# Adjacency attention with a layer norm: scales taken by stretch, so that scores begin on the first 1024 rows

## The chip, the cores and the metric

The kernel runs on one core of a Trainium2 chip. Its metric is the device time of one execution in microseconds (us), the median over the runs.

## The reference

x is 8192 x 128 and ks is 8192 x 128, both fp32; adj is 8192 x 8192 int32, mostly zeros (a sparse adjacency).

```python
def reference(x, adj, ks):
    scores = jnp.einsum('nd,md->nm', x, ks)
    scores = jax.nn.leaky_relu(scores, negative_slope=0.2)
    scores = jnp.where(adj > 0, scores, -9e15)
    attn = jax.nn.softmax(scores, axis=1)
    h = x + jnp.einsum('nm,md->nd', attn, ks)
    m = jnp.mean(h, axis=-1, keepdims=True)
    v = jnp.var(h, axis=-1, keepdims=True)
    return (h - m) / jnp.sqrt(v + 1e-5)
```

## The kernel before

The rows of x are taken in 32 blocks of 256 (BLOCKS, BLOCK), the 8192 rows of ks in 64 tiles of 128, four tiles to a group: 16 groups to a block (GROUPS), 512 in all. Every engine runs through the same list of slots (SLOTS); in slot s it does what is due for group s and, with fixed delays, for earlier groups. Each engine takes its instructions in the order of the program, and semaphores tie the engines together.

For group g of block b the path is as follows. TensorE computes scores transposed (rows of ks on the partitions) in PSUM, from fp16 pairs high + low of both operands, three matmuls per tile (`score`, L618 to L620), in one of two score buffers, so score(g) waits for mask(g - 2). ScalarE applies the leaky slope and takes the scales off (`bend`, L397, with the factor `shrink`). VectorE negates and masks with adj into a ring of 24 buffers in SBUF (`mask`, L525) and keeps the running minimum (`least`, L540). After the 16th group the minimum of each column is found (`columns` L545, `turn` L627, `lowest` L561, `spread` L637, and `spread` on ScalarE, L421, which copies it to SBUF as `floor`). It is then subtracted from the group (`gap`, 19 slots behind, split between VectorE, L556, and GpSimd, L318), ScalarE takes the exponential (L403, 21 slots behind) and copies part of the tiles to fp16 (`high_part`, L410, 22 behind), GpSimd computes the fp16 rest (`low_part`, L323, 22 behind), and TensorE adds up the weighted rows (`weigh`, L652 to L668, 23 behind): one or two tiles of a group in fp32 against `k_rows`, the others in fp16 pairs against `k_parts`. In slot 38 of a block VectorE divides and adds x (`finish`, L569 to L577); the norm follows on GpSimd and ScalarE.

Ahead of the slots stands the preparation that the change is about. fp16 pairs need x and ks scaled by powers of two, taken from the largest magnitude. The kernel loads the whole of ks_t (8 pieces of 1024 columns, 512 KB each, in ring buffers 8 to 15) and the whole of x_t (8 such pieces, in ring buffers 16 to 23). VectorE bounds the pieces of ks_t (L465), GpSimd takes the maximum over the partitions (`partition_all_reduce`, L274), and `power` (L470 to L478) makes a scale and its inverse in short operations that wait for each other. ScalarE and VectorE bound the pieces of x_t by turns (L367, L465), between the first four splits of ks_t; then the second maximum, the scale of x, and `shrink` (L510). `split_ks_t` writes kt_hi on ScalarE (L372); kt_lo comes from VectorE for the first four pieces (L484), from GpSimd for the others (L280, L284). `split_x` does it for a block of x (L378, then L490 or L291, L294); from block 1 on in slot 16 b - 11.

The rows of ks for the last product are loaded by 32 DMAs once all scales are known (L239, L242); ScalarE copies those in fp16 in slot 6 (`high_rows`, L415), GpSimd scales them and k_rows and takes the rest (`part_rows`, L303, L305, L308) ahead of its first slot. mask(18) to mask(22) wait for k_lo_ready, since the raw rows lie in ring buffers 18 to 22. adj comes in loads of two groups, 1 MB, three buffers (L219). All DMAs are issued by SyncE in one queue.

## Time and profile before

| | us |
|---|---|
| median of 3 runs | 1573.85 (1573.39 to 1574.77) |
| the profiled execution's own time | 1574.71 |
| its span in the profile | 1572.5 |
| TensorE busy | 1505.3 (96%) |
| VectorE busy | 1508.1 (96%) |
| ScalarE busy | 1466.0 (93%) |
| GpSimd busy | 1437.6 (91%) |
| mean DMA rate | 188 GB/s |

The profile shows one execution. Busy times are sums over the whole span, so a stretch in which one engine alone sets the pace does not show in them; the busy times by stretch do. In the timelines each row is an instruction or a run of the same instructions, with its start, its duration, and in brackets how long its engine had been idle and what ended that.

### The profile page before, as it was taken

The page shows a single profiled execution, that of the slowest core. Times are in us where ns is not written, and L with a number is a line of the kernel's source. Part 1 is how long each engine was busy: PE and PEld are TensorE (multiplying, and loading weights), DVE is VectorE, ACT ScalarE, POOL GpSimd, SP SyncE. Part 2 cuts the span into 40 slices and gives each one's busy share as a digit, 9 for nine tenths or more (in the row PEclk, how much of TensorE's full clock was granted, in tenths as well). Part 3 has the DMA queues.
Part 4 walks back from the last instruction along what each step waited for, and adds up shares of the span by engine and source line. Part 5 has one row for each costly group of instructions (what it writes and reads, how often), then busy time and mean ns, then how long its engine had stood idle before and what let it go on. Part 6 is the DMA issues. An engine that isn't in the chain of part 4 may idle for free.

```text
span 1572.5 us, 42991 instructions
## 1 busy us (share of the span) xinstructions
PE 1505.3 (96%) x16832; PEld 1418.3 (90%) x16832; DVE 1508.1 (96%) x1788; ACT 1466.0 (93%) x1810; POOL 1437.6 (91%) x1237
## 2 busy tenths in 40 slices
PE   1689999999999999999999999999999999999997
PEld 1479999999999999999999999999999999999996
DVE  6899999999999999999999999999999999999983
ACT  4489999999999999999999999999999999999997
POOL 1789999999999999999999999999999999999998
PEclk9999999999999999999999999999999999999999
DMA  9755555455555555555555555545555555555520
GB/s 357 261 202 180 185 198 198 166 197 196 192 181 197 187 197 179 194 198 193 181 186 199 183 188 199 196 166 198 197 188 185 197 186 196 181 195 196 190 70 8
DMA packets 67530, 296.38 MB, mean 188 GB/s; under 512 B 6400, under 2 KB 32512, under 8 KB 34560
## 3 DMA queue, kind: packets, MB, share of 16 engines
q1 hardware_dynamic: 67328, 293.63, 53.2%
q8 instruction: 134, 2.20, 0.6%
q14 instruction: 68, 0.56, 0.1%
HBM read 289.41 MB, written 4.19 MB: 187 GB/s over the span
## 4 chain that ended last, share of the span: by engine, by line
PE 74%; ACT 11%; issue 8%; DVE 3%; POOL 2%; DMA 1%; SPq 1%; ACTq 0%; DVEq 0%; POOLq 0%
PE weighted L652 20%; PE scores L618 11%; PE scores L620 11%; PE scores L619 11%; PE weighted L668 7%; PE weighted L664 6%; PE weighted L666 6%; ACT ring L403 5%; ACT pt_hi L410 4%; DVE running L540 1%; DMA ring<-in_x_t 1%; ACT xt_hi L378 1%; PE floors L637 1%; POOL pt_lo L323 1%; POOL ring L318 1%
## 5 line engine op out<-in xcount | busy, mean ns | idle before, releaser
L318 POOL TENSOR_TENSOR ring<-ring,floor 128x512 f32<-128x512 f32 (+2 forms) x512 | 713.1, 1393 | 64.9 <-ACT floor L421 64.9
L323 POOL TENSOR_TENSOR pt_lo<-ring,pt_hi 128x512 f16<-128x512 f32 (+1 forms) x512 | 658.6, 1287 | 14.5 <-ACT pt_hi L410 11.4
L525 DVE SCALAR_TENSOR_TENSOR ring<-adj_sb,scores 128x1024 f32<-128x1024 int32 x512 | 620.7, 1212 | 12.1 <-ACT scores L397 7.4
L397 ACT ACTIVATE scores<-scores,shrink 128x1024 f32<-128x1024 f32 x512 | 554.2, 1082 | 74.5 <-PE scores L620 69.4
L618 PE MATMUL scores<-xt_hi,kt_hi 128*128 128x256 f16 x2048 | 559.8, 273 | 51.7 <-DVE xt_lo L490 29.4
L403 ACT ACTIVATE ring<-ring,lift 128x1024 f32<-128x1024 f32 x512 | 582.7, 1138 | 1.6 <-POOL ring L318 1.6
L620 PE MATMUL scores<-xt_hi,kt_lo 128*128 128x256 f16 x2048 | 560.2, 274 | 0.0
L619 PE MATMUL scores<-xt_lo,kt_hi 128*128 128x256 f16 x2048 | 559.9, 273 | 0.0
L540 DVE TENSOR_TENSOR running<-ring,running 128x1024 f32<-128x1024 f32 x448 | 547.2, 1222 | 0.1
L652 PE MATMUL weighted<-k_rows,ring 128*128 128x129 f32 x3584 | 488.0, 276 | 2.1 <-DVE y L577 1.3
L652 PEld LDWEIGHTS weighted<-k_rows,ring 128*128 128x128 f32 x3584 | 440.8, 192 | 14.4 <-ACT ring L403 9.8
L664 PE MATMUL weighted<-k_parts,pt_hi 128*128 128x129 f16 x2304 | 419.4, 219 | 3.0 <-POOL pt_lo L323 2.9
L668 PE MATMUL weighted<-k_parts,pt_lo 128*128 128x129 f16 x2304 | 420.0, 221 | 0.0
L666 PE MATMUL weighted<-k_parts,pt_hi 128*128 128x128 f16 x2304 | 418.6, 219 | 0.0
L410 ACT ACTIVATE pt_hi<-ring 128x512 f16<-128x512 f32 (+1 forms) x512 | 344.7, 673 | 0.7 <-PE weighted L668 0.2
L556 DVE TENSOR_TENSOR ring<-ring,floors 128x512 f32<-128x512 f32 (+2 forms) x512 | 314.6, 621 | 2.9 <-ACT floor L421 2.9
L618 PEld LDWEIGHTS scores<-xt_hi,kt_hi 128*128 128x128 f16 x2048 | 201.2, 98 | 75.3 <-issue 29.4
L664 PEld LDWEIGHTS weighted<-k_parts,pt_hi 128*128 128x128 f16 x2304 | 226.9, 98 | 3.6 <-issue 2.4
L666 PEld LDWEIGHTS weighted<-k_parts,pt_hi 128*128 128x128 f16 x2304 | 222.8, 97 | 6.4
L668 PEld LDWEIGHTS weighted<-k_parts,pt_lo 128*128 128x128 f16 x2304 | 222.8, 97 | 0.0
L620 PEld LDWEIGHTS scores<-xt_hi,kt_lo 128*128 128x128 f16 x2048 | 200.7, 98 | 24.4
L619 PEld LDWEIGHTS scores<-xt_lo,kt_hi 128*128 128x128 f16 x2048 | 200.4, 98 | 18.1
(54 smaller groups left out, 433.6 us busy)
## 6 DMA issues: line engine op xcount, KB each, us to landing
adj_sb<-in_adj SPq DMA_DIRECT2D x256, 1024.0 KB, 4.8
ring<-in_ks_t SPq DMA_DIRECT2D x8, 512.0 KB, 6.5
ring<-in_x_t SPq DMA_DIRECT2D x8, 512.0 KB, 12.6
xt_raw<-in_x_t SPq DMA_DIRECT2D x32, 128.0 KB, 5.0
x_row<-in_x SPq DMA_DIRECT2D x32, 128.0 KB, 5.8
out<-normed SPq DMA_DIRECT2D x32, 128.0 KB, 5.1
k_rows<-in_ks SPq DMA_DIRECT2D x12, 128.0 KB, 3.1
ring<-in_ks SPq DMA_DIRECT2D x12, 128.0 KB, 3.0
```

The source lines that it names most:

```text
L318: nc.gpsimd.tensor_tensor(here, here, below, ALU.subtract).then_inc(gap_ready, 1)
L323: nc.gpsimd.tensor_tensor(pt_lo[:, g % PARTS, 0:QUAD - whole, :], ring[:, g % RING, whole:, :], pt_hi[:, g % PARTS, 0:QUAD - whole, :], AL ...
L403: nc.scalar.activation(here, here, ACT.Exp, bias=lift[:, :], scale=-(2.0 ** SHRINK))\
L525: nc.vector.scalar_tensor_tensor(ring[:, g % RING, :, :], adj_sb[:, n % ADJS, half * QUAD:(half + 1) * QUAD, :], 0.0, scores[:, g % 2, :, ...
L540: nc.vector.tensor_tensor(running[:, :, :], here, so_far, ALU.min).then_inc(running_ready, 1)
L618: nc.tensor.matmul(to, kt_hi[:, cols], xt_hi[:, at, :], start=True, stop=False)
L619: nc.tensor.matmul(to, kt_hi[:, cols], xt_lo[:, at, :], start=False, stop=False)
L620: last = nc.tensor.matmul(to, kt_lo[:, cols], xt_hi[:, at, :], start=False, stop=True)
L652: nc.tensor.matmul(weighted[:, j * LANES:(j + 1) * LANES], ring[:, g % RING, t, j * P:(j + 1) * P], k_rows[:, FIRST_WHOLE[q] + t, 0:LANES] ...
L664: nc.tensor.matmul(weighted[:, at:at + LANES], pt_hi[:, g % PARTS, t, cols], high, start=False, stop=False, skip_group_check=True)
L666: nc.tensor.matmul(weighted[:, at:at + D], pt_hi[:, g % PARTS, t, cols], low, start=False, stop=False, skip_group_check=True)
L668: last = nc.tensor.matmul(weighted[:, at:at + LANES], pt_lo[:, g % PARTS, t, cols], high, start=False, stop=done, skip_group_check=True)
```

## The change

- **Scales in stages.** ks_t gets three scales, for its pieces 0, 1 to 3, and 4 to 7 (CUTS); the rows of ks for the last product get the scale of all pieces (K_ALL). x gets four scales, for blocks 0 to 2, 3 to 10, 11 to 20 and 21 to 31 (X_CUTS). They are computed in six stages (STAGES): stage 0 (piece 0, blocks 0 to 2) ahead of the first score, stage 1 right after score(0), stage 2 (pieces 4 to 7, and all) at slots 5 and 6, stages 3 to 5 (the other sets of x) behind `lowest` of blocks 1, 9 and 19. `shrink` becomes a table with a column for each pair of scales.
- **How a stage is computed.** The maximum over the partitions is taken by TensorE and VectorE in place of GpSimd: a matmul of the column, broadcast, with eye lays the 128 values along a row of PSUM (`magnitudes`), and VectorE reduces them (`most`).
- **x is bounded block by block.** x_t is no longer loaded whole. The first three blocks come in one load of 384 KB into xt_raw, which has three buffers now; each later block is loaded once more into x_probe (`load_probe`, two slots ahead) and bounded by ScalarE (`bound_x`) in the slots of `probe_slot`: 12, 14, ... 26, then 30, 42, ... 138, then 150, 164, ... 290.
- **ks_t in units.** The splits go by units of 512 columns (one group). kt_lo of units 0 to 2 comes from VectorE, of 3 to 15 from GpSimd. ScalarE bounds the pieces 1, 2, 4, 5, 6, 7, VectorE 0 and 3. Splits and bounds stand between the first slots.
- **The rows of ks** are loaded two DMAs per slot among the loads of adj, in slots 0 to 15; `high_rows` goes in quarters in slots 12 to 15; `part_rows` waits for the last quarter. The raw rows lie in ring buffers 19 to 23 now.
- **adj** comes in loads of one group, 512 KB, with six buffers.
- `dynamic_dma_scratch_size=4096` is passed when the program is built.

```diff
-    EARLY = 4
+
+    X_SETS, K_SETS, K_ALL, SCALES = (0, 5, 6, 7), (1, 2, 3), 4, 8
+    CUTS = (0, 1, 4, STEPS)
+    X_CUTS = (0, 3, 11, 21, BLOCKS)
+
+    STAGES = ((0, 2), (2, 3), (3, 5), (5, 6), (6, 7), (7, 8))
+    MAGNITUDES = (2, 4, 6, 7, 8, 9)
+    SCALE_STEPS = 5
+    DVE_UNITS = 3
     ONES, LANES = D, D + 1
...
+        def probe_slot(b):
+
+            x = x_set(b)
+            start, step = ((0, 0), (12, 2), (30, 12), (150, 14))[x]
+            return start + step * (b - X_CUTS[x])
...
             def load_adj(n):
-                wait(sp, masked_ready, LOAD * (n - ADJS + 1))
-                b, h = divmod(n, GROUPS // LOAD)
-                sp.dma_start(adj_sb[:, n % ADJS, :, :], adj[b, h, :, :, :]).then_inc(adj_loaded[n % ADJS], 16)
+                wait(sp, masked_ready, n - ADJS + 1)
+                b, j = divmod(n, GROUPS)
+                sp.dma_start(adj_sb[:, n % ADJS, :, :], adj[b, j, :, :, :]).then_inc(adj_loaded[n % ADJS], 16)
+
+            def load_probe(b):
+                wait(sp, mag_x_ready, b - X_CUTS[1])
+                sp.dma_start(x_probe[:, :], x_t_v[b, :, :]).then_inc(x_probe_loaded, 16)
...
-            load_xt(0)
-            for n in range(ADJS):
+            load_ks_t(0)
+            sp.dma_start(xt_raw.rearrange("p a n -> p (a n)"), x_t[:, 0:X_CUTS[1] * BLOCK]).then_inc(x_first_loaded, 16)
+            for c in range(1, 4):
+                load_ks_t(c)
+            for n in range(3):
                 load_adj(n)
...
+                load_ks_t(n + 4)
+            load_ks_t(STEPS - 1)
+            for n in range(3, ADJS):
+                load_adj(n)
             load_x(0)
             load_x(1)
...
+                if s + ADJS < ALL:
+                    load_adj(s + ADJS)
+                if s < 8:
+                    load_ks_raw(2 * s)
+                    load_ks_raw(2 * s + 1)
+                elif s < 16:
+                    load_k_rows(2 * (s - 8))
+                    load_k_rows(2 * (s - 8) + 1)
+                for b in range(X_CUTS[1], BLOCKS):
+                    if s == probe_slot(b) - 2:
+                        load_probe(b)
...
-            def low_ks_t(c):
-                cols = slice(c * STEP, (c + 1) * STEP)
-                pool.wait_ge(kt_hi_ready, c + 1)
-                nc.gpsimd.tensor_scalar(ks_t_raw[:, cols], ks_t_raw[:, cols], scale_k, 1.0, ALU.mult, ALU.mult)\
+            def low_ks_t(u):
+                cols = unit(u)
+                pool.wait_ge(kt_hi_ready, u + 1)
+                nc.gpsimd.tensor_scalar(ks_t_raw[:, cols], ks_t_raw[:, cols], scale_k(u), 1.0, ALU.mult, ALU.mult)\
                     .then_inc(kt_scaled_ready, 1)
...
-                pool.wait_ge(kt_lo_ready, c)
+                pool.wait_ge(kt_scaled_ready, u - DVE_UNITS + 1)
                 nc.gpsimd.tensor_tensor(kt_lo[:, cols], ks_t_raw[:, cols], kt_hi[:, cols], ALU.subtract)\
                     .then_inc(kt_lo_ready, 1)
 
...
                 pool.wait_ge(k_scaled_ready, 1)
                 nc.gpsimd.tensor_tensor(low, ks_raw, high, ALU.subtract).then_inc(k_lo_ready, 1)
+                pool.wait_ge(k_rows_loaded, 16 * GROUPS)
+                nc.gpsimd.tensor_scalar(k_rows[:, :, 0:D], k_rows[:, :, 0:D], scale_rows, 1.0, ALU.mult, ALU.mult)\
+                    .then_inc(k_rows_ready, 1)
 
...
+            for u in range(DVE_UNITS, GROUPS):
+                low_ks_t(u)
+                if u == 9:
+                    split_x(1)
             part_rows()
             for s in SLOTS:
...
+            def bound_ks_t(c, n):
+                act.wait_ge(ks_t_loaded[c], 16)
+                wait(act, mag_k_bounded, n)
+                nc.scalar.activation(junk, ks_t_raw[:, c * STEP:(c + 1) * STEP], ACT.Abs,
+                                     accum_out=mag_k[:, c:c + 1]).then_inc(mag_k_bounded, 1)
+
+            def bound_x(b):
+                act.wait_ge(x_probe_loaded, 16 * (b - X_CUTS[1] + 1))
+                nc.scalar.activation(x_probe[:, :], x_probe[:, :], ACT.Abs, accum_out=mag_x[:, b:b + 1])\
...
+            def split_ks_t(u):
+                cols = unit(u)
+                act.wait_ge(scale_step, scales_there(k_set(u)))
+                nc.scalar.activation(kt_hi[:, cols], ks_t_raw[:, cols], ACT.Copy, scale=scale_k(u))\
...
-            for c in range(0, STEPS, 2):
-                bound_x(c)
-                if c == 0:
-                    act.wait_ge(scale_step, 4)
-                if c // 2 < EARLY:
-                    split_ks_t(c // 2)
-            act.wait_ge(scale_step, 8)
+            bound_ks_t(1, 0)
             split_x(0)
-            for c in range(EARLY, STEPS):
-                split_ks_t(c)
-            split_x(1)
-            act.wait_ge(scale_step, SCALE_STEPS)
+            split_ks_t(0)
+            split_ks_t(1)
+            bound_ks_t(2, 1)
+            bound_ks_t(4, 2)
...
+                b, u = divmod(g, GROUPS)
+                x, k = x_set(b), k_set(u)
+                if b == 0:
+                    act.wait_ge(scale_step, SCALE_STEPS * (k + 1))
+                elif b in X_CUTS and u == 0:
+                    act.wait_ge(scale_step, SCALE_STEPS * (x_stage(b) + 1))
+                nc.scalar.activation(here, here, ACT.Prelu, scale=shrink[:, x, k:k + 1], alpha=SLOPE)\
+                    .then_inc(bent_ready, 1)
...
+            def high_rows(n):
...
+                act.wait_ge(scale_step, scales_there(2))
+                rows = slice(n * PARTEDS // 4, (n + 1) * PARTEDS // 4)
+                nc.scalar.activation(k_parts[:, rows, HIGH:HIGH + D], ks_raw[:, rows, :], ACT.Copy, scale=scale_rows)\
+                    .then_inc(k_hi_ready, 1)
...
                 g = group(s, 0)
                 if g is not None:
                     bend(g)
+                if s == 0:
+                    split_ks_t(2)
+                if s < 5:
+                    split_ks_t(s + 3)
+                if 1 <= s < 4:
+                    bound_ks_t(s + 4, s + 2)
+                if 5 <= s < 13:
+                    split_ks_t(s + 3)
                 if s == 6:
-                    high_rows()
+                    split_x(1)
+                if 12 <= s < 16:
+                    high_rows(s - 12)
+                for b in range(X_CUTS[1], BLOCKS):
+                    if s == probe_slot(b):
+                        bound_x(b)
...
+            def most(stage):
+
+                at = slice(*STAGES[stage])
+                many = at.stop - at.start
+                start = SCALE_STEPS * stage
+                if stage < 3:
+                    spread_out = floors.rearrange("p a n -> p (a n)")[:, 0:many * P]
+                else:
+                    spread_out = running[:, 2, 0:many * P]
+                dve.wait_ge(mag_spread_ready, stage + 1)
+                nc.vector.tensor_reduce(mag_all[:, at], spread_out.rearrange("p (c m) -> p c m", c=many), AX.X, ALU.max)\
+                    .then_inc(mag_all_ready, 1)
+                dve.wait_ge(mag_all_ready, stage + 1)
+                nc.vector.tensor_scalar(expo[:, at], mag_all[:, at].bitcast(I32), EXP_MASK, None, ALU.bitwise_and)\
                     .then_inc(scale_step, 1)
-                dve.wait_ge(scale_step, 4 * n + 1)
-                nc.vector.tensor_scalar(expo[:, one], expo[:, one], float(MIN_EXP * MANT), None, ALU.max)\
+                dve.wait_ge(scale_step, start + 1)
+                nc.vector.tensor_scalar(expo[:, at], expo[:, at], float(MIN_EXP * MANT), None, ALU.max)\
...
+                dve.wait_ge(scale_step, start + 4)
+                if stage < 3:
+                    k = slice(K_SETS[stage], K_SETS[stage] + 1)
+                    to, by = shrink[:, 0, stage:stage + 1], f32_column(unscale, X_SETS[0])
+                else:
+                    k = slice(K_SETS[0], K_SETS[-1] + 1)
+                    to, by = shrink[:, stage - 2, :], f32_column(unscale, X_SETS[stage - 2])
+                nc.vector.tensor_scalar(to, unscale[:, k].bitcast(F32), by, 2.0 ** -SHRINK, ALU.mult, ALU.mult)\
+                    .then_inc(scale_step, 1)
+
+            def split_ks_t(u):
+                cols = unit(u)
+                dve.wait_ge(kt_hi_ready, u + 1)
+                nc.vector.scalar_tensor_tensor(kt_lo[:, cols], ks_t_raw[:, cols], scale_k(u), kt_hi[:, cols],
+                                               ALU.mult, ALU.subtract).then_inc(kt_lo_dve_ready, 1)
...
-            for c in range(STEPS):
-                dve.wait_ge(ks_t_loaded[c], 16)
-                magnitude(mag_k[:, c:c + 1], ks_t_raw[:, c * STEP:(c + 1) * STEP])
-            dve.wait_ge(mag_step, STEPS)
-            magnitude(mag[:, 1:2], mag_k[:, :])
-            power(1, 0)
-            dve.wait_ge(scale_step, 4)
-            for c in range(1, STEPS, 2):
-                if c // 2 < EARLY:
-                    split_ks_t(c // 2)
-                dve.wait_ge(x_t_loaded[c], 16)
-                magnitude(mag_x[:, c:c + 1], x_t_raw[:, c * STEP:(c + 1) * STEP])
-            dve.wait_ge(mag_step, MAG_STEPS - 1)
-            dve.wait_ge(mag_x_ready, STEPS // 2)
-            magnitude(mag[:, 0:1], mag_x[:, :])
-            power(0, 1)
-            dve.wait_ge(scale_step, 8)
-            nc.vector.tensor_scalar(shrink[:, :], unscale_x, unscale_k, 2.0 ** -SHRINK, ALU.mult, ALU.mult)\
-                .then_inc(scale_step, 1)
+            dve.wait_ge(ks_t_loaded[0], 16)
+            magnitude(mag_k[:, 0:1], ks_t_raw[:, 0:STEP])
+            dve.wait_ge(x_first_loaded, 16)
+            magnitude(mag[:, X_SETS[0]:X_SETS[0] + 1], xt_raw.rearrange("p a n -> p (a n)"))
+            most(0)
             split_x(0)
+            split_ks_t(0)
+            split_ks_t(1)
+            dve.wait_ge(ks_t_loaded[3], 16)
+            magnitude(mag_k[:, 3:4], ks_t_raw[:, 3 * STEP:4 * STEP])
+            dve.wait_ge(mag_step, 3)
+            dve.wait_ge(mag_k_bounded, 2)
+            magnitude(mag[:, K_SETS[1]:K_SETS[1] + 1], mag_k[:, CUTS[1]:CUTS[2]])
+            most(1)
...
-                if 18 <= g < 23:
+                if 19 <= g < 24:
                     dve.wait_ge(k_lo_ready, 1)
...
                 g = group(s, 0)
                 if g is not None:
                     mask(g)
+                if s == 0:
+                    split_ks_t(2)
+                if s == 4:
+                    dve.wait_ge(mag_k_bounded, 6)
+                    magnitude(mag[:, K_SETS[2]:K_SETS[2] + 1], mag_k[:, CUTS[2]:CUTS[3]])
+                    magnitude(mag[:, K_ALL:K_ALL + 1], mag_k[:, :])
+                if s == 5:
+                    most(2)
+                for x in range(1, len(X_SETS)):
+                    if s == GROUPS * (X_CUTS[x] - 1):
+                        dve.wait_ge(mag_x_ready, X_CUTS[x + 1] - X_CUTS[1])
+                        magnitude(mag[:, X_SETS[x]:X_SETS[x] + 1], mag_x[:, X_CUTS[x]:X_CUTS[x + 1]])
                 b = whole(s, AT_LOWEST)
                 if b is not None:
                     lowest(b)
+                    if b + 2 in X_CUTS[1:-1]:
+                        most(x_stage(b + 2))
...
                 if j == 0:
                     pe.wait_ge(xt_lo_ready, b + 1)
-                if b == 0:
-                    pe.wait_ge(kt_lo_ready, j * QUAD * P // STEP + 1)
+                if b == 0 and j < DVE_UNITS:
+                    pe.wait_ge(kt_lo_dve_ready, j + 1)
+                if b == 0 and j >= DVE_UNITS:
+                    pe.wait_ge(kt_lo_ready, j + 1 - DVE_UNITS)
...
+            def magnitudes(stage, to):
+
+                wait(pe, mag_all_ready, stage)
+                first, end = STAGES[stage]
+                for i, column in enumerate(range(first, end)):
+                    if i == 0:
+                        pe.wait_ge(mag_step, MAGNITUDES[stage])
+                    mine = mag_k[:, 0:1] if column == K_SETS[0] else mag[:, column:column + 1]
+                    last = nc.tensor.matmul(to[:, i * P:(i + 1) * P], mine.to_broadcast([P, P]), eye[:, :],
+                                            start=True, stop=True)
+                last.then_inc(mag_spread_ready, 1)
...
+            bank = floors.rearrange("p a n -> p (a n)")
+            magnitudes(0, bank)
             for s in SLOTS:
+                if s == 6:
+                    magnitudes(2, bank)
                 g = group(s, 0)
                 if g is not None:
                     score(g)
+                if s == 0:
+                    magnitudes(1, bank)
                 b = whole(s, AT_TURN)
                 if b is not None:
                     turn(b)
+                    if b + 2 in X_CUTS[1:-1]:
+                        magnitudes(x_stage(b + 2), running[:, 2, :])
...
```

## Rows read from the trace of the kernel before

**Rows 1.** The page's first part: busy us (share of the span) xinstructions.

```profile
PE 1505.3 (96%) x16832; PEld 1418.3 (90%) x16832; DVE 1508.1 (96%) x1788; ACT 1466.0 (93%) x1810; POOL 1437.6 (91%) x1237
```

**Rows 2.** Busy time by stretch: us, busy of each engine (xinstructions), PEclk, DMA share, GB/s.

```profile
10.00:20.00 10.00, 0.00 (x0) 0.00 (x0) 7.87 (x12) 4.71 (x7) 0.38 (x1) 1.00 1.03 413
...
40.00:44.00 4.00, 2.33 (x22) 1.77 (x19) 4.00 (x4) 1.09 (x1) 3.92 (x3) 1.00 0.90 272
...
58.00:60.00 2.00, 2.00 (x11) 1.21 (x10) 1.92 (x2) 0.53 (x2) 2.00 (x2) 0.50 0.95 377
...
400.00:800.00 400.00, 399.72 (x4504) 378.61 (x4502) 395.88 (x474) 385.91 (x480) 378.80 (x325) 1.00 0.54 190
```

**Rows 3.** Timeline of the start: start, duration, instruction [idle before, releaser].

```profile
4.37 10.22 DVE L465 TENSOR_REDUCE mag_k<-ring 128x1 f32<-128x1024 f32 x8 [4.37 <-DMA ring<-in_ks_t]
...
15.34 0.15 DVE L470 TENSOR_SCALAR expo<-mag_all 128x1 int32<-128x1 int32 x1 [0.55 <-POOL mag_all L274]
...
15.96 1.15 ACT L372 ACTIVATE kt_hi<-ring,scale 128x1024 f16<-128x1024 f32 x1 [0.16 <-DVE unscale L478]
...
29.41 0.37 PE L618 MATMUL scores<-xt_hi,kt_hi 128*128 128x256 f16 x1 [29.41 <-DVE xt_lo L490]
```

**Rows 4.** Timelines of SyncE, VectorE and ScalarE in the first block.

```profile
28.52 7.95 SPq L239 DMA_DIRECT2D k_rows<-in_ks  x16
...
52.91 1.22 DVE L525 SCALAR_TENSOR_TENSOR ring<-adj_sb,scores 128x1024 f32<-128x1024 int32 x1 [4.61 <-DMA adj_sb<-in_adj]
...
74.23 1.21 DVE L525 SCALAR_TENSOR_TENSOR ring<-adj_sb,scores 128x1024 f32<-128x1024 int32 x1
75.36 1.22 DVE L540 TENSOR_TENSOR running<-ring,running 128x1024 f32<-128x1024 f32 x1
...
72.49 1.09 ACT L397 ACTIVATE scores<-scores,shrink 128x1024 f32<-128x1024 f32 x1 [1.18 <-PE scores L620]
```

**Rows 5.** Groups by line: out<-in, xcount | busy us, mean ns | idle before.

```profile
L637 PE MATMUL floors<-eye,low 128*128 128x128 f32 x128 | 19.8, 278 | 0.0
L378 ACT ACTIVATE xt_hi<-xt_raw,scale 128x256 f16<-128x256 f32 x32 | 16.0, 500 | 3.8 <-DVE unscale L478 3.8
L284 POOL TENSOR_TENSOR kt_lo<-ring,kt_hi 128x1024 f16<-128x1024 f32 x4 | 9.4, 2342 | 0.3
L367 ACT ACTIVATE ring<-ring 128x1024 f32<-128x1024 f32 x4 | 4.2, 1056 | 13.5 <-DMA ring<-in_x_t 13.4
```

**Rows 6.** Timelines of GpSimd, VectorE and ScalarE from the ks rows to mask 21.

```profile
51.79 4.11 POOL L303 TENSOR_SCALAR ring<-ring,scale 128x4608 f32<-128x4608 f32 x1 [0.45 <-ACT k_parts L415]
55.87 3.29 POOL L305 TENSOR_SCALAR k_rows<-k_rows,scale 128x3584 f32<-128x3584 f32 x1
59.13 8.59 POOL L308 TENSOR_TENSOR k_parts<-ring,k_parts 128x4608 f16<-128x4608 f32 x1
84.27 4.26 POOL L318 TENSOR_TENSOR ring<-ring,floor 128x768 f32<-128x768 f32 x3 [16.56 <-ACT floor L421]
...
83.93 1.22 DVE L525 SCALAR_TENSOR_TENSOR ring<-adj_sb,scores 128x1024 f32<-128x1024 int32 x1
...
89.99 1.21 DVE L525 SCALAR_TENSOR_TENSOR ring<-adj_sb,scores 128x1024 f32<-128x1024 int32 x1
...
86.11 1.15 ACT L403 ACTIVATE ring<-ring,lift 128x1024 f32<-128x1024 f32 x1 [0.46 <-POOL ring L318]
87.17 1.07 ACT L397 ACTIVATE scores<-scores,shrink 128x1024 f32<-128x1024 f32 x1
```

**Rows 7.** DMA issues on the page: out<-in, count, size, median us to landing.

```profile
xt_raw<-in_x_t SPq DMA_DIRECT2D x32, 128.0 KB, 5.0
```

**Rows 8.** Timeline of TensorE: two starts after a pause.

```profile
54.19 0.39 PE L618 MATMUL scores<-xt_hi,kt_hi 128*128 128x256 f16 x1 [5.48 <-DVE ring L525]
...
91.26 0.28 PE L618 MATMUL scores<-xt_hi,kt_hi 128*128 128x256 f16 x1 [1.38 <-DVE ring L525]
```

**Rows 9.** Timeline of VectorE at the finish of a later block.

```profile
838.75 0.22 DVE L569 TENSOR_SCALAR denom<-weighted,scale 128x2 f32<-128x2 f32 x1 [0.28 <-PE weighted L668]
```

More of the change, by code:

```diff
@@ L130, in adj_attention_layernorm @@
         ks_t_loaded = [sem(f"ks_t_loaded{c}") for c in range(STEPS)]
-        x_t_loaded = [sem(f"x_t_loaded{c}") for c in range(STEPS)]
+        x_probe_loaded = sem("x_probe_loaded")
+        x_first_loaded = sem("x_first_loaded")
         k_rows_loaded = sem("k_rows_loaded")
@@ L138, in adj_attention_layernorm @@
         adj_loaded = [sem(f"adj_loaded{j}") for j in range(ADJS)]
-        xt_loaded = [sem(f"xt_loaded{j}") for j in range(2)]
+        xt_loaded = [sem(f"xt_loaded{j}") for j in range(3)]
         xrow_loaded = [sem(f"xrow_loaded{j}") for j in range(2)]
@@ L144, in adj_attention_layernorm @@
         mag_step = sem("mag_step")
+        mag_k_bounded = sem("mag_k_bounded")
+        mag_spread_ready = sem("mag_spread_ready")
         mag_all_ready = sem("mag_all_ready")
@@ L196, in whole, with unit, k_set, x_set @@
             return b if over == 0 and 0 <= b < BLOCKS else None
+        def unit(u):
+            return slice(u * QUAD * P, (u + 1) * QUAD * P)
+        def k_set(u):
+            return sum(u * QUAD * P >= c * STEP for c in CUTS[1:])
+        def x_set(b):
+            return sum(b >= c for c in X_CUTS[1:])
+        def f32_column(table, column):
+            return table[:, column:column + 1].bitcast(F32)
+        def scale_k(u):
+            return f32_column(scale, K_SETS[k_set(u)])
+        def scale_x(b):
+            return f32_column(scale, X_SETS[x_set(b)])
+        scale_rows = f32_column(scale, K_ALL)
+        def scales_there(stage):
+            return SCALE_STEPS * stage + 4
+        def x_stage(b):
+            return x_set(b) + 2 if x_set(b) else 0
+        def probe_slot(b):
+            x = x_set(b)
+            start, step = ((0, 0), (12, 2), (30, 12), (150, 14))[x]
+            return start + step * (b - X_CUTS[x])
         def least_count(g):
@@ L249, in _ @@
                     store(b)
-                if s % LOAD == 1 and s // LOAD + ADJS < ALL // LOAD:
-                    load_adj(s // LOAD + ADJS)
+                if s + ADJS < ALL:
[9 more added lines that the diff above has]
+                        load_probe(b)
                 b = whole(s, AT_SPLIT_X - 3)
-                if b is not None and b > 1:
+                if b is not None and b > 2:
                     load_xt(b)
@@ L379, in split_x @@
                     .then_inc(xt_hi_ready, 1)
-            for c in range(0, STEPS, 2):
-                bound_x(c)
-                if c == 0:
-                    act.wait_ge(scale_step, 4)
-                if c // 2 < EARLY:
-                    split_ks_t(c // 2)
-            act.wait_ge(scale_step, 8)
+            bound_ks_t(1, 0)
             split_x(0)
-            for c in range(EARLY, STEPS):
-                split_ks_t(c)
-            split_x(1)
-            act.wait_ge(scale_step, SCALE_STEPS)
+            split_ks_t(0)
@@ L396, in bend @@
                 here = scores[:, g % 2, :, :]
-                nc.scalar.activation(here, here, ACT.Prelu, scale=shrink[:, :], alpha=SLOPE).then_inc(bent_ready, 1)
+                b, u = divmod(g, GROUPS)
[6 more added lines that the diff above has]
+                    .then_inc(bent_ready, 1)
             def exponentials(g):
@@ L471, in power @@
                     .then_inc(scale_step, 1)
-                dve.wait_ge(scale_step, 4 * n + 1)
-                nc.vector.tensor_scalar(expo[:, one], expo[:, one], float(MIN_EXP * MANT), None, ALU.max)\
+                dve.wait_ge(scale_step, start + 1)
+                nc.vector.tensor_scalar(expo[:, at], expo[:, at], float(MIN_EXP * MANT), None, ALU.max)\
                     .then_inc(scale_step, 1)
-                dve.wait_ge(scale_step, 4 * n + 2)
-                nc.vector.tensor_scalar(scale[:, one], expo[:, one], -1.0, float((254 + TOP) * MANT), ALU.mult, ALU.add)\
+                dve.wait_ge(scale_step, start + 2)
@@ L477, in power @@
+                nc.vector.tensor_scalar(scale[:, at], expo[:, at], -1.0, float((254 + TOP) * MANT), ALU.mult, ALU.add)\
                     .then_inc(scale_step, 1)
-                nc.vector.tensor_scalar(unscale[:, one], expo[:, one], -float(TOP * MANT), None, ALU.add)\
+                nc.vector.tensor_scalar(unscale[:, at], expo[:, at], -float(TOP * MANT), None, ALU.add)\
                     .then_inc(scale_step, 1)
-            def split_ks_t(c):
-                cols = slice(c * STEP, (c + 1) * STEP)
-                dve.wait_ge(kt_hi_ready, c + 1)
-                nc.vector.scalar_tensor_tensor(kt_lo[:, cols], ks_t_raw[:, cols], scale_k, kt_hi[:, cols],
-                                               ALU.mult, ALU.subtract).then_inc(kt_lo_ready, 1)
+                dve.wait_ge(scale_step, start + 4)
```

119 lines of the change are left out of this document (44 added, 75 removed).

## The prediction

> **What bounds the kernel now.** I read the page's first part, then the same busy times by stretch, then the timelines of the start, of the end of the first block and of one later block boundary. The totals look like a tie [rows 1]: TensorE, VectorE and ScalarE are all busy for 93 to 96% of the span. By stretch they separate [rows 2]: from 400 to 800 us TensorE is busy 399.7 of 400 us, VectorE 395.9, ScalarE 385.9. So from some point near 91 us to about 1520 us the work is paced by TensorE, and only two things can change the time there: work put on TensorE, or a delay that another engine's thin reserve (4.1 us in 400 on VectorE, 14.1 on ScalarE) can't take up. What is left to gain is ahead of 91 us. There TensorE sits idle until 29.41 us [rows 3], since the scales need the largest magnitude of all of ks_t and all of x_t, and 8.4 MB must arrive first at 413 GB/s. Then the first block runs at VectorE's pace of one mask and one minimum, 1.13 us from start to start and so 2.26 per group, broken by one wait for adj: group 6 is masked only at 52.91, after 4.6 us of idle VectorE, because the next adj load stood behind 32 pieces of ks in the queue, 16 of them taking 7.95 us to issue [rows 4]. The mask of group 15 starts at 74.23. I call this moment T, as everything later hangs on it.
>
> **The new start, step by step.** The first ks_t piece lands at 4.37 us, as before; the 393 KB of x behind it take 0.95 us more at 413 GB/s. VectorE bounds both (8 such pieces took 10.22 us; here 1.2, then three quarters of that) until 6.4. The maximum over partitions was one GpSimd call; now it is two fp32 matmuls against eye, each two instructions. At full clock four such instructions take 0.6 us (0.28 each, overlapping); a cold TensorE gets double spacing, so 1.1. One VectorE reduction of 256 elements from PSUM follows, 0.4 (1024 of them take under 1.3), then the short operations, 0.62 from the first to ScalarE's start [rows 3, 5]. ScalarE starts on x near 8.7; its 0.50, VectorE's 0.5 for x_lo and 0.6 for the first unit of kt_lo (512 columns, half of the 1.22 of a mask [rows 4]) bring the first score to about 10.3, 19 us earlier than now.
>
> Not all of that arrives at T. Between the first groups stand works that used to be done ahead. On VectorE: the units 0 to 2 (0.6 each), the bound of piece 3 (1.2), and two more scale computations of 1.2 each: I get mask 0 at 14.7, mask 1 at 16.9. On ScalarE: 1024 columns cost 1.05 [rows 5] plus 0.2 for the accumulator, and slots 1 to 3 each hold a bend (1.05), a split of 512 columns (0.55) and such a bound (1.25), 2.85 us in all, more than VectorE's 2.26. This puts mask 2 at 19.7, mask 3 at 22.4, mask 4 at 25.2. The scale of the last stretch comes after mask 5 (28.0), its split stands ahead of bend 6, and split_x(1) ahead of bend 7: mask 6 at 31.9, mask 7 at 34.2. GpSimd's 13 units cost 0.46 (512 of the 4608 columns that take 4.11 [rows 6]) plus half of 2.34 [rows 5] each, about 1.7 us, under the 2.26 of a slot, with 1.2 for x in between: unit 15 is done near 45, before its score. From mask 7 on I take the pace of now, 2.26: mask 15 at 52.3. Slots 12 to 15 add quarter copies of ks rows (4.1 / 4 = 1.0 each) and probes. ScalarE then has 2.1 to 3.1 us per slot; a bend may start only when the score is there, 1.74 ahead of its mask (72.49 against 74.23), so 0.65 us of a late bend is taken up: I charge 0.3. The second probe is issued in slot 12 behind adj and two pieces of k_rows, 2.6 us after mask 12 starts, and lands some 3.3 us later (5.0 now [rows 7], behind 1 MB of adj that takes 2.5; here behind 0.75 MB, of which 1.4 us are over: 2.9, and a little for the issue); ScalarE wants it at 4.9 and gets it at 5.9, and loses 0.9. So T becomes 53.5. Its bounds: 50 if ScalarE's extra work hides in slots 1 to 4, 57 if slots 7 to 15 run at 2.6 us, the pace of a score at the 0.50 clock [rows 2] followed by bend and mask, two slots a round. Gain at T: **20.7 us** (17 to 24).
>
> Transfers: by adj 15 the queue has moved 4.2 (ks_t) + 0.4 + 8.4 (adj) + 4.2 (ks) + 0.3 MB. At 413 GB/s, and with ks at the 272 of the stretch in which its pieces came [rows 2], that is 32 + 15 us, done by 50 with the starting latency, and each adj is asked for six masks ahead (17 us or more in the first slots, 13 later): no wait, with some 5 us to spare. The loads of adj become half as big. The row for 512 KB loads is that of 10 to 20 us, 413 GB/s with all 16 engines busy. The Trainium skill (DMA: Bandwidth & Descriptors, Rules for kernel authors and Bandwidth) asks for 1 MiB per DMA to reach 75% of peak; the trace disagrees with it as far as 512 KB in a full queue goes. By that rule at 326 GB/s (an estimate, 75% of the page's 435) adj and ks_t would take 39 us in place of 31 and T would be some 3 us later.
>
> **What is given back at the hand-over.** This is the step that speaks against the change. Now GpSimd works through the ks rows at 51.8 to 67.7, and then waits 16.6 us for the first floor: free. The new order has the last quarter copied by ScalarE in slot 15, done at about T + 1.1. Then GpSimd does 4.11 + 8.59 + 3.29 = 16.0 us [rows 6] with nothing between, up to T + 17.1. Mask 19, which needs the 12.7 us part, now comes at T + 9.7 (83.93); it will wait until T + 13.9. Worse, gap(0) is behind this on GpSimd's queue: now at T + 10.0 (84.27), then at T + 17.1; it takes 1.84 until exp(0) starts, exp(0) 1.1, and bend 21 stands behind exp(0) on ScalarE. So bend 21 starts at T + 20.1 where it is T + 12.9 now, and mask 21 starts at T + 21.2 where it is T + 15.8, because VectorE was itself late by 1.7. Score 23 waits for mask 21 and weigh(0) stands behind it: this is the moment from which TensorE never rests (91.26, T + 17.0). It moves to T + 22.5. Loss **5.5 us**. Slots 20 to 26 also hold four probes of 0.5 to 0.6 us; ScalarE has then 2.7 us of work in a pace of 2.9, so I add **0.6**. Bounds of both: 4 (ScalarE finds its quarters done sooner) to 8.
>
> Between score 20 and score 21 TensorE will be idle for about 5 us. Now such a pause (5.5 us, before 54.19) was followed by scores at a granted clock of 0.50, the 1.2 GHz level, still so from 58 to 60 us; the pause of 1.4 before 91.26 was not [rows 2, 8]. If that reaches into the stretch that TensorE paces, some 5.3 us of half speed cost 2.7; scores 21 and 22 have room for it. I take **0.5** (0 to 2.7).
>
> **What is added to the steady part.** Three scale computations (for blocks 3, 11, 21) of 1.2 us on VectorE, right behind lowest(b). A block is 46.7 us (4504 instructions in 400 us, 526 to a block), VectorE rests 0.5 us in it, 0.28 of that at finish [rows 2, 9], and TensorE's next block waits for y: 1.2 less 0.4 is 0.8, times 3: **2.4** (0 to 3.6). On TensorE three fp32 columns, 0.22 each: **0.7**. 29 probes of 0.50 + 0.1 to 0.2 on ScalarE, 14 to 20 us in all. Most fall in slots in which the bend ends well ahead of its mask (by 1.7 us for group 21 [rows 6]); those of slot numbers 2 and 4 within a block (66, 114, 164, 178, 276, 290) hit the stretch in which floor and exp are waited for, 0.2 us each: **1.3** (0 to 5). The 256 more DMA issues cost SyncE 0.5 us each [rows 4] in slots of 2.9 us with one or two of them: nothing, and if SyncE were late, six buffers cover 17 us.
>
> **Sum**: 20.7 - 5.5 - 0.6 - 0.5 - 2.4 - 0.7 - 1.3 = 9.7 us less. The tail is untouched. The durations come from the profiled execution (span 1572.5, time 1574.71); it is 0.9 us above the median of the runs, so I take 9.7 from the median 1573.85: **1564.2 us**.
>
> **Rivals.** *The late extras hide*: the 4.4 us of the steady part are taken up by VectorE's 4.1 and ScalarE's 14.1 us of rest in 400. For it: probes are short and spread. Against: at boundaries there is no rest. 1559.8. *The first block is slower*: ScalarE or the clock keeps 2.6 us per slot, and the pause before weigh(0) costs the full 2.7: 1564.2 + 3.5 + 2.2 = 1569.9. For it: the clock did fall beside a lightly used TensorE; against: groups 6 to 15 took 21.3 us, 2.37 each, though the first three of them met the slow clock [rows 4]. *Transfers pace the first block*: if everything, adj too, moves at the 272 GB/s of the stretch with mixed pieces, 17.5 MB take 64 us, T is about 65, 11.5 later: 1575.7, nothing gained. Against: in that stretch SyncE issued 128 KB each 0.5 us, which is itself 260 GB/s. *The other side, slower*: each probe delays the bend, the bend the mask, the mask the score, and the reserve is never rebuilt, as ScalarE, VectorE and TensorE go in lock step. 29 x 0.6 = 17.4 in place of 1.3 + 0.6 and the full 3.6 for 2.4 make 1564.2 + 15.5 + 1.2 = 1580.9. It ends slower than before from the point where over 13 of the 17.4 us get through. Against: ScalarE already takes squares, normalise and split_x in single slots, up to 0.5 us, and TensorE stays at 399.7 of 400.
>
> **How the numbers follow.** Forecast 0.52 (own range 1560.5 to 1568), extras hide 0.18, slower first block 0.15, transfers 0.09, slower 0.06. Differences under 0.2% (3.1 us) can't be told from no change. Forecast, hidden extras and two thirds of the slower block give 0.80 faster; the rest of that, and most of the transfer case, 0.13 the same; the last one and a bit of the transfer case 0.07 slower. The range 1557 to 1572 leaves out the slower case, the transfer case and little else.
>
> **What would show it.** The first score near 10.3 us; mask 15 near 53.5, and no VectorE idle put down to adj; GpSimd's three row operations directly behind the last quarter, exp(0) following gap(0) at T + 19; the first weigh at T + 24; the block period still 46.7 us away from three boundaries; no adj wait. If the start of weigh(0) is earlier than 77 us or later than 81, the first two parts are wrong; if the rest from there to the end is not 2 to 7 us longer than now, the steady part is.

## The result, and the profile after

The changed kernel takes 1569.47 us (median of 8 runs, 1567.06 to 1571.30) against 1574.20 for the kernel before in 8 runs of the same chip: a ratio of 0.997 with a 95% interval of 0.9961 to 0.9979. It is faster, by 4.7 us; 9.6 were forecast. So the direction held, and half of the gain is missing: the time lies in the range 1557 to 1572, but outside my own range for the forecast case, 1560.5 to 1568. The profiled execution took 1569.98 us, its span is 1568.1, 4.4 less than before. The runs lie 4.2 us apart, those of before 1.5.

The timelines of VectorE, ScalarE, GpSimd and TensorE in the changed kernel, as far as the hand-over to TensorE, the moment from which TensorE sets the pace (start, duration, instruction, idle time before and its releaser). A "probe" is one of the 29 second loads of x (`load_probe`) that ScalarE bounds (`bound_x`):

```profile
11.10 0.37 PE L725 MATMUL scores<-xt_hi,kt_hi 128*128 128x256 f16 x1 [3.23 <-DVE kt_lo L583]
...
49.20 0.42 ACT L426 ACTIVATE x_probe<-x_probe 128x256 f32<-128x256 f32 x1 [1.73 <-DMA x_probe<-in_x_t]
...
50.71 1.22 DVE L617 SCALAR_TENSOR_TENSOR ring<-adj_sb,scores 128x1024 f32<-128x1024 int32 x1 [2.03 <-ACT scores L461]
...
55.40 1.22 DVE L617 SCALAR_TENSOR_TENSOR ring<-adj_sb,scores 128x1024 f32<-128x1024 int32 x1
...
61.25 0.42 ACT L426 ACTIVATE x_probe<-x_probe 128x256 f32<-128x256 f32 x1 [3.73 <-DMA x_probe<-in_x_t]
...
60.90 8.61 POOL L358 TENSOR_TENSOR k_parts<-ring,k_parts 128x4608 f16<-128x4608 f32 x1
69.48 4.25 POOL L360 TENSOR_SCALAR k_rows<-k_rows,scale 128x3584 f32<-128x3584 f32 x1
...
65.36 5.23 DVE L631 TENSOR_TENSOR running<-ring 128x1024 f32<-128x1024 f32 x1
70.51 1.21 DVE L617 SCALAR_TENSOR_TENSOR ring<-adj_sb,scores 128x1024 f32<-128x1024 int32 x1
...
77.70 1.22 DVE L617 SCALAR_TENSOR_TENSOR ring<-adj_sb,scores 128x1024 f32<-128x1024 int32 x1 [1.05 <-ACT scores L461]
...
78.98 0.28 PE L725 MATMUL scores<-xt_hi,kt_hi 128*128 128x256 f16 x1 [2.53 <-DVE ring L617]
80.30 1.06 PE L771 MATMUL weighted<-k_rows,ring 128*128 128x129 f32 x8
```

The first score starts at 11.10, 18.3 us earlier than in [rows 3]. Mask 15 starts at 55.40 (before: 74.23 [rows 4]), mask 19 at 70.51, mask 21 at 77.70, score 23 at 78.98, the first weigh at 80.30. Before, score 23 was at 91.26 [rows 8]. So 12.3 us of the gain reach the hand-over, and only 4.4 the end: 8 us are lost later, in the part that TensorE paces. Busy time by stretch shows it (us, busy of each engine, PEclk, DMA share, GB/s), to be held against the last line of [rows 2]:

```profile
400.00:800.00 400.00, 398.43 (x4485) 376.54 (x4484) 395.21 (x479) 385.11 (x499) 377.59 (x323) 1.00 0.59 193
```

TensorE did 4485 instructions where it did 4504, though its only new work in this stretch is one product, of two instructions, for a late scale. The start of the column minimum, once in each block, says where. In the kernel before it comes each 46.70 us; in the changed kernel:

```profile
347.23 1.22 DVE L636 TENSOR_REDUCE col_min<-running 128x256 f32<-128x1024 f32 x1
...
394.73 1.22 DVE L636 TENSOR_REDUCE col_min<-running 128x256 f32<-128x1024 f32 x1
...
441.14 1.22 DVE L636 TENSOR_REDUCE col_min<-running 128x256 f32<-128x1024 f32 x1
```

Block 7 took 47.50, block 8 46.41. From the one of block 1 to the one of block 21 it is 941.24 us, before 933.78: 7.5 us lost, in the blocks 2, 4, 7, 10, 13, 17 and 20. From the one of block 21 to the one of block 31, past the last probe and the last scale, it is 466.07 us in both kernels. Two things end there, so the experiments part them. The rows of the waits point at one (engine, line, waited for: us, times, longest; from 80 to 1500 us):

```profile
ACT x_probe L426 <- DMA x_probe<-in_x_t: 8.0, 11, 1.3
```

### The profile page after: what moved, and what is told of

It is laid out like the page before. It is cut to its first block, busy times and chain, and to the rows that moved or that the text cites. A ratio compares the mean times of both kernels' runs of the same rounds, so it can differ in the third digit from the quotient of the medians.

```text
span 1568.1 us, 43439 instructions
## 1 busy us (share of the span) xinstructions
PE 1511.9 (96%) x16848; PEld 1421.2 (91%) x16848; DVE 1503.9 (96%) x1809; ACT 1475.3 (94%) x1883; POOL 1452.7 (93%) x1253
## 4 chain that ended last, share of the span: by engine, by line
PE 61%; issue 13%; DVE 10%; ACT 10%; POOL 3%; DMA 2%; DVEq 0%; SPq 0%; ACTq 0%; POOLq 0%
PE weighted L771 17%; PE scores L725 9%; PE scores L727 9%; PE scores L726 9%; PE weighted L787 5%; PE weighted L783 5%; PE weighted L785 5%; ACT ring L468 4%; DVE running L631 4%; DVE ring L647 3%; ACT pt_hi L475 3%; DMA x_probe<-in_x_t 2%; DVE ring L617 2%; POOL pt_lo L376 1%; ACT scores L461 1%
## 5 line engine op out<-in xcount | busy, mean ns | idle before, releaser
L376 POOL TENSOR_TENSOR pt_lo<-ring,pt_hi 128x512 f16<-128x512 f32 (+1 forms) x512 | 658.9, 1287 | 22.4 <-ACT pt_hi L475 20.0
```

What stands on the lines that cost most here:

```text
L376: nc.gpsimd.tensor_tensor(pt_lo[:, g % PARTS, 0:QUAD - whole, :], ring[:, g % RING, whole:, :], pt_hi[:, g % PARTS, 0:QUAD - whole, :], AL ...
```

## The experiments

Each kernel was timed in rounds against the kernel before on the same chip (1574.3 to 1574.7 us). Between experiments I compare medians. Theory "landing": the probes cost what ScalarE waits for their data, with a bend behind it in its queue. Rival: their own 0.5 us of work, or the late scales.

**Probes issued earlier** (x_probe in three buffers).

```diff
-        x_probe = sb("x_probe", [P, BLOCK], F32)
+        x_probe = sb("x_probe", [P, 3, BLOCK], F32)
...
-                    if s == probe_slot(b) - 2:
+                    if s == probe_slot(b) - 5:
                         load_probe(b)
```

> The changed kernel, but each probe of x (the load that bound_x reads) is issued 5 slots ahead in place of 2, into three buffers. The same work is done. Theory 'landing': ScalarE stands with a bend queued behind a probe that has not landed (in the changed kernel 11 such waits, 8.0 us, after 80 us, and 1.7, 3.7, 1.0 and 0.5 us ahead of that). Then nearly all of the loss by probes goes: the column minimum of block 1 comes some 2 us earlier and the blocks 4, 7, 13 and 17 run at 46.7 us again, together 5 us less than the changed kernel, near 1564.5. Rival 'the work itself': the 0.5 us that each probe takes on ScalarE is what gets through; then nothing changes, 1569 to 1570, and the block periods stay.

Measured: 1563.21 us (ratio 0.993, 0.9918 to 0.9943), 6.3 less than the changed kernel, and the runs lie within 0.8 us. Blocks 4, 7, 13 and 17 take 46.83, 46.83, 46.65 and 46.70 us. The probes' row in the changed kernel's groups of instructions (count, then busy us and mean ns, then idle ahead):

```profile
L426 ACT ACTIVATE x_probe<-x_probe 128x256 f32<-128x256 f32 x29 | 12.0, 413 | 15.2 <-DMA x_probe<-in_x_t 14.9
```

And one of the probes in the new run's timeline of ScalarE:

```profile
779.98 0.41 ACT L428 ACTIVATE x_probe<-x_probe 128x256 f32<-128x256 f32 x1
```

It follows on the instruction before it without idle time, as all 29 do. All 29 still do their work, so the rival of their own work falls. The same probe in the changed kernel, with its issue by SyncE:

```profile
781.57 0.43 SPq L262 DMA_DIRECT2D x_probe<-in_x_t  x1
...
786.61 0.42 ACT L426 ACTIVATE x_probe<-x_probe 128x256 f32<-128x256 f32 x1 [1.11 <-DMA x_probe<-in_x_t]
```

The idle time at the end of the second row is the wait: issued at 781.57, wanted at 785.5, there at 786.6: two slots are 5.9 us from bend to bend (778.57 to 784.43), but the load goes out only once the mask of its slot is done, 3.0 us behind the start of that slot's bend, and lands behind 512 KB of adj.

**One slot more only** (two buffers).

```diff
-        x_probe = sb("x_probe", [P, BLOCK], F32)
+        x_probe = sb("x_probe", [P, 2, BLOCK], F32)
...
-                    if s == probe_slot(b) - 2:
+                    if s == probe_slot(b) - 3:
                         load_probe(b)
```

> The changed kernel with each probe of x issued 3 slots ahead in place of 2, into two buffers. Theory 'landing': in the steady part a probe took 3.6 us (median) to land and was wanted 3 to 4 us after its issue; one slot more (2.9 us) covers all of the steady waits, so the blocks 4, 7, 13 and 17 run within 0.2 us of 46.7; in the first block, where the queue is full, 2.3 us more do not cover all. 1563 to 1565, near the run with 5 slots (1563.2). Rival: the wait needs much more lead, or it is the number of buffers; then above 1566.

Measured: 1563.54 us, within the expectation. ScalarE's waits for probes are 1.9 us in all, and none after 80 us. It is lead that was short, by less than one slot.

**No probes at all, and then no late scales either.** In the first, load_probe and bound_x are left out and mag_x is a constant; in the second also stages 3 to 5, and all blocks use the scale of the first three.

```diff
-                    if s == probe_slot(b):
-                        bound_x(b)
...
-                    if b + 2 in X_CUTS[1:-1]:
-                        most(x_stage(b + 2))
```

> The changed kernel without the 29 probes: neither load nor bound; the bounds of the blocks 3 to 31 are a constant. All six scale computations stay. Both theories: the loss by probes goes whole, 5 to 6 us less than the changed kernel, 1563.5 to 1564.5; 'landing' expects it within 1 us of the run with probes 5 slots ahead, 'the work itself' expects 4 us or more between the two.

> As the run without probes, and without the three late scale computations (stages 3 to 5); all blocks use the scale of the first three. Theory: each costs what block 20 shows in the changed kernel, 0.92 us, so 2.8 us less than the run without probes, near 1561. Rival (VectorE's rest at finish takes them up, and the long blocks 2 and 10 are long because of their probes alone): under 1 us.

Measured: 1562.15 and 1558.87 us. Probes cost 7.3 us as they were, 1.1 when they have landed. The scales cost 3.3. By the trace it is 0.9 to 1.1 each: without probes the blocks 2, 10 and 20 take 47.32, 47.77 and 47.62 us, without the stages 46.39, 46.70 and 46.70. The rival, that VectorE's rest takes them up, falls.

**The hand-over: the scaling of k_rows left out.**

```diff
-                nc.gpsimd.tensor_scalar(k_rows[:, :, 0:D], k_rows[:, :, 0:D], scale_rows, 1.0, ALU.mult, ALU.mult)\
-                    .then_inc(k_rows_ready, 1)
+                nc.gpsimd.memset(minus_half[:, :], -0.5).then_inc(k_rows_ready, 1)
```

> The changed kernel without GpSimd's scaling of k_rows (4.25 us, between k_lo and gap(0)); the rows are used unscaled, so part of the scaling is left out. Theory 'hand-over queue': gap(0) is late only because GpSimd is still at the rows, so the first weigh comes 3.5 to 4.2 us earlier and the whole 3.5 to 4.2 us shorter, near 1565.5. Rival: mask 19 and the slow clock after the pause set the moment anyway; then under 1 us.

Measured: 1569.55 us, no gain. My theory fell. gap(0) comes 4.5 us earlier (69.24 for 73.71), but the first weigh only 1.4 (78.88 for 80.30). The runs of both kernels lie over 4 us apart, so a gain of 1.4 would not show in the medians; the waits for probes are 16.9 us here in place of 14.9. VectorE, and score 21 at half clock, come next:

```profile
71.51 0.40 PE L724 MATMUL scores<-xt_hi,kt_hi 128*128 128x256 f16 x1 [4.24 <-DVE ring L616]
...
78.88 1.06 PE L770 MATMUL weighted<-k_rows,ring 128*128 128x129 f32 x8
```

Mask 19 stood at 70.24, 1.0 us after the low part was ready, and from it VectorE needs 6.05 us of its own work to mask 21 (76.29). Both waits end within a microsecond or so of each other, and taking one away leaves the other. So the next runs, all with probes 5 slots ahead, took away the first of them.

**part_rows in quarters.** GpSimd starts on a quarter when ScalarE has copied it.

```diff
+                for n in range(4):
+                    rows = slice(n * PARTEDS // 4, (n + 1) * PARTEDS // 4)
+                    raw = ks_raw[:, rows, :]
+                    pool.wait_ge(k_hi_ready, n + 1)
+                    nc.gpsimd.tensor_scalar(raw, raw, scale_rows, 1.0, ALU.mult, ALU.mult).then_inc(k_scaled_ready, 1)
...
+                    nc.gpsimd.tensor_tensor(k_parts[:, rows, LOW:LOW + D], raw, k_parts[:, rows, HIGH:HIGH + D],
+                                            ALU.subtract).then_inc(k_lo_ready, 1)
```

> The run with probes 5 slots ahead (1563.2), and part_rows in four quarters: GpSimd scales a quarter of the raw rows and takes its low part as soon as ScalarE has copied that quarter (slots 12 to 15), in place of all at once after the last. The same work is done. Theory 'k_lo sets the hand-over': mask 19 waits for the 8.6 us low part, and mask 21, score 23 and the first weigh follow 6 us behind it; the quarters (3.2 us each, from 47 us on) are done near 60 to 61 us in place of 66.6, mask 19 comes at its own time (T + 9.7, near 62.5 in place of 67.7), the first weigh near 72 in place of 78.7, and the time is 5 to 6.5 us less, near 1557.5. Rival: what is gained at the hand-over is lost behind it (GpSimd is still late with the scaling of k_rows and gap(0), TensorE's clock): under 2 us less.

Measured: 1558.47 us (ratio 0.9899, 0.9884 to 0.9914), 4.7 less than with early probes alone, just short of the 5 to 6.5 that I expected. Its timelines of GpSimd and TensorE:

```profile
59.75 2.28 POOL L360 TENSOR_TENSOR k_parts<-ring,k_parts 128x1152 f16<-128x1152 f32 x1
62.00 4.25 POOL L363 TENSOR_SCALAR k_rows<-k_rows,scale 128x3584 f32<-128x3584 f32 x1
66.20 4.29 POOL L374 TENSOR_TENSOR ring<-ring,floor 128x768 f32<-128x768 f32 x3
...
72.82 1.06 PE L775 MATMUL weighted<-k_rows,ring 128*128 128x129 f32 x8
```

The low part is done at 62.0 in place of 66.7, the first weigh starts at 72.8 in place of 78.7. The clock has a part in it: the pause of TensorE ahead of score 21 falls from 6.1 to 1.1 us, and score 23 takes 1.3 us in place of 2.5.

**The low part left out** but for one tile.

```diff
-                nc.gpsimd.tensor_tensor(low, ks_raw, high, ALU.subtract).then_inc(k_lo_ready, 1)
+                nc.gpsimd.tensor_tensor(low[:, 0:1, :], ks_raw[:, 0:1, :], high[:, 0:1, :], ALU.subtract).then_inc(k_lo_ready, 1)
```

> The run with probes 5 slots ahead, with the low part of the ks rows left out but for one tile (the 8.6 us operation of GpSimd becomes 0.3 us). Theory 'k_lo sets the hand-over': mask 19 is never late, the first weigh comes as in the kernel before, 17 to 18 us behind the mask of group 15, and the time is 5 to 7 us less than 1563.2; it agrees within 1 us with the run in quarters. Rival (the clock, ScalarE, or the scaling of k_rows sets it): 2 us less or not at all.

Measured: 1558.58 us, as in quarters within 0.2, and 4.6 less than with early probes alone, short of the 5 to 7 that I expected. The quarters give back as much as leaving the operation out. But my picture of it was wrong: mask 19 was still late, at T + 11.4, and the first weigh came 20.9 us behind mask 15, not 17 to 18. By the trace, the minimum ahead of mask 19 ran beside the scaling of k_rows and took 3.05 us, and score 23 ran at half clock, 2.3 us in place of 1.3:

```profile
62.05 3.05 DVE L634 TENSOR_TENSOR running<-ring 128x1024 f32<-128x1024 f32 x1
```

**Quarters alone,** with the probes as in the change.

> The changed kernel with part_rows in quarters alone, probes 2 slots ahead as they were. If the two causes add up, it is as much below 1569.5 as the run in quarters is below 1563.2, 5 to 6 us. If an earlier hand-over is given back at the probes, which would then wait longer for their data as everything is paced tighter, it is 1 to 3 us.

Measured: 1565.01 us, 4.5 less than 1569.47. The gain is close to the 4.7 that the quarters bring with early probes: the two causes add up, and what is won at the hand-over is not given back. It is a little under the 5 to 6 that I expected.

**adj in loads of 1 MB,** three buffers.

> The run with probes 5 slots ahead, with adj loaded in 1 MB for two groups and three buffers, as in the kernel before. Theory: the size of these loads costs nothing, 1563.2 within 1 us; the DMA share falls from 0.59 to 0.54. Rival (the rule of 1 MiB per DMA): the 512 KB loads slowed the first block, then it is 2 us or more faster. It could also be slower by up to 1.5 us at the start, as piece 4 of ks_t comes later.

Measured: 1563.94 us against 1563.21. The larger loads gain nothing; the DMA share from 400 to 800 us is 0.56 for 0.57, not the 0.54 that I expected. Mask 2 comes at 21.44, with loads of 512 KB at 20.05: score 2 started 0.35 us later and then ran at half clock (granted clock 0.50 from 18 to 20 us, 1.00 with the loads of 512 KB), and bend 2 waited for it. Mask 2 waited for bend 2 and not for adj.

**The best version**: quarters, early probes, and one late scale less, the probes of blocks 11 to 31 only 6 slots apart.

```diff
-    X_CUTS = (0, 3, 11, 21, BLOCKS)
+    X_CUTS = (0, 3, 11, BLOCKS)
...
-            start, step = ((0, 0), (12, 2), (30, 12), (150, 14))[x]
+            start, step = ((0, 0), (12, 2), (32, 6))[x]
```

> The run in quarters with probes 5 slots ahead (1558.5), and three scales of x in place of four (blocks 0 to 2, 3 to 10, 11 to 31), so two late scale computations in place of three; the probes of blocks 11 to 31 stand 6 slots apart, in slots 32 to 152. Theory: a late scale computation costs 0.92 us, and probes that have landed cost 0.02 us each wherever they stand: 1557.5. Rival: 20 probes in 8 blocks are too dense for ScalarE's rest (2.9 probes of 0.5 us per block against 1.6 us of rest), and the time is 1558.5 or more.

Measured: 1557.61 us (ratio 0.9893, 0.9878 to 0.9908), 0.9 less than the quarters, 11.9 less than the changed kernel.

## Why half of the gain came

- *The new start* held: the first score was forecast at 10.3 and came at 11.10; masks 0, 1, 2, 3, 4, 5, 6 and 7 were forecast at 14.7, 16.9, 19.7, 22.4, 25.2, 28.0, 31.9 and 34.2 and came at 15.36, 17.75, 20.40, 23.05, 25.70, 28.10, 32.10 and 34.37. No VectorE idle is put down to adj. The rival that transfers pace the first block is out.
- *T* was 55.40, forecast 53.5. The probe that held it up is that of slot 12: issued at 44.43, it was read at 49.20, 1.73 us after ScalarE wanted it, and VectorE was idle for 2.03 us. The one of slot 14, for which the sum charged 0.9, had landed when ScalarE came to it at 53.90. So the charge stood at the wrong probe and was 1.1 too small. Another 0.6 is mask 8: score 8 ran at half clock after a pause of 2.5 us (granted clock 0.55 from 33 to 36 us), while with early probes it ran at full clock after the same pause. With probes 5 slots ahead T is 52.56; my sum without its 0.9 says 52.6. That it fits to the tenth is luck: in six other runs with adj in 512 KB loads in which no probe was waited for ahead of T it is 52.87 to 53.66.
- *The hand-over* held in size: mask 21 at T + 22.3 (forecast 21.2), score 23 at T + 23.6 (22.5). The order of causes I had wrong: "worse, gap(0)" is worth about 1 us beyond mask 19, not more. One thing I had not seen: the minimum of group 17, the one minimum of a block that reads two ring buffers, took 5.23 us. It ended at 70.59, 1.1 us behind GpSimd's low part. By the Trainium skill (SBUF — State Buffer, Who interferes with whom) a VectorE instruction with two SBUF inputs contends with a GpSimd instruction that reads SBUF. The trace agrees: 5.23 us beside the low part against 1.23 with GpSimd idle, and 1.22 for the minimum that takes one input from PSUM. Here mask 19 was waiting for the low part anyway, so all but 1 us of it is hidden. With the low part left out it is not: the minimum took 3.05 us, and mask 19 came 1.7 us later behind T than in the kernel before.

The same minimum in the kernel before, with GpSimd idle:

```profile
82.61 1.23 DVE L540 TENSOR_TENSOR running<-ring 128x1024 f32<-128x1024 f32 x1
```

- *The clock*: 0.5 was charged. In the changed kernel scores 21, 22 and 23 ran at full clock after pauses of 2.9, 1.7 and 2.5 us, so nothing was lost there. With early probes the pause ahead of score 21 was 6.1 us, and the granted clock was 0.50 from 68 to 72 us and again from 76 to 79. Mask 21 and score 23 came as far behind T as in the changed kernel (22.3 and 23.6 us), but score 23 took 2.5 us in place of 1.3, and so the first weigh gained 1.6 us of the 2.8 by which T was earlier. The length of the pause alone does not tell: score 19 of the changed kernel ran at half clock after 2.3 us (granted clock 0.51 from 64 to 67).

The window from 68 to 72 us of the run with early probes (columns as in [rows 2], so 0.50 is PEclk):

```profile
68.00:72.00 4.00, 2.74 (x12) 1.60 (x12) 4.00 (x5) 0.00 (x0) 4.00 (x2) 0.50 0.48 162
```

- *The late scales* held: 2.4 + 0.7 forecast, 2.9 by the block periods, 3.3 by the medians. How the cost divides between VectorE and TensorE no run shows.
- *The probes* are the term that failed. The sum had 0.9 in the first block, 0.6 at the hand-over and 1.3 in the steady part, 2.8 in all; they cost 7.3 by the medians, 7.9 by the spans: 2.7 up to the first weigh, where the sum had 1.5, and 5.2 behind it, where it had 1.3. In block 0 I worked out that a probe is wanted ahead of its landing. In the steady part I counted only its work (no more than 1.1 us for 29 probes, all told) and never asked the same question there, although the row for such a load said 5.0 us [rows 7]. A wait at the head of ScalarE's queue holds bend, exp and pt_hi of all groups behind it. The rival "the other side" had that chain, but with the work of the probe at its head in place of its landing. (By its own terms it ends slower than before once over 10.4 of its 17.4 us get through, 9.7 + 1.9 - 1.2, not 13.) Of the two signs that I had named, the first weigh at 80.30 lay within its 77 to 81, and the other showed the fault: from the first weigh to the end it took 1479.9 us before and 1487.8 now, 7.9 longer, where 2 to 7 was the bound.
- 7.3 less 2.8 is 4.5, and 9.6 less 4.7 is 4.9: the one term accounts for the miss. Without probes the gain is 12.1 us, and the sum without its 2.8 says 12.5; the smaller errors above, of both signs, nearly cancel.
- *The rival with the right number*: "the first block is slower" said 1569.9, and 1569.47 came. That is luck. The mean pace from mask 7 to mask 15 was 2.6 us, as it said, but it is made of one slot of 4.4 us (a probe's landing), one of 2.9 and the rest at about 2.3; T was 55.40 and not 57, and the 2.2 us that it put on the clock at the hand-over did not come.

## What to carry to other kernels

A load that another engine waits for in its order has a lead that counts from the moment at which its issue is free to go (here behind a mask) to the moment at which the reader stands there, and this must exceed the landing time in every stretch, not only where the queue is full; one slot more was worth 6 us. A one-time task on a shared engine should be cut to the pieces in which its input arrives. When a wait is removed and nothing moves, look for the one that ended within a microsecond of it.

## What the runs showed of the hardware

A 128 KB load behind 512 KB of adj took 3.6 us at the median, and 5.0 in the case above, with the DMA engines 59% busy. The kernel whose waits ended on such landings spread over 4.2 us in 8 runs; the same kernel with them covered over 0.8 in 5. Loads of 512 KB and of 1 MB of adj made no difference to the time (1563.2 and 1563.9). The minimum of group 17 (two SBUF inputs of 128x1024) took 1.23 us with GpSimd idle, in the kernel before; in the changed kernel and its ten variants it started while a GpSimd instruction that reads SBUF was under way, took 1.8 to 6.8 us, and ended 1.1 us behind that instruction each time. After the same pause of 2.5 us score 8 ran at full clock in three runs (probes 5 slots ahead, quarters with them, quarters alone) and wholly or partly at half clock in the others.
